# Cross-attention strips by way of DRAM, reciprocals over 16 slots, steps written out

## The edit

The two parts of each operand are stored to new DRAM tensors, four transfers of 256 KB a tile, and each strip of all four heads is then loaded from there by one transfer, six of 256 KB a tile. A tile's parts are stored two steps ahead and its strips loaded one step ahead; `hi` and `lo` are free once they are stored. The eight reciprocal pieces go to every second of the 16 slots, `rsum` has two buffers, the row statistics move to slots 2, 4 and 8, ScalarE's split of the queries to slot 11, and GpSimd does its second subtraction before it scales. `straight` writes all steps out, without a loop.

```diff
...
+def straight(step, steps, rounds, tail):
+
+    for k in range(steps * rounds):
+        step(k // steps, k % steps, first=k < steps, last=k >= steps * (rounds - 1))
+    for s in range(tail):
+        step(rounds, s, tail=True)
+
+
 def cross_attention(nc, sh):
...
         ssum = sb("ssum", [P, 2, E], F32)
-        rsum = sb("rsum", [P, E], F32)
+        rsum = sb("rsum", [P, 2, E], F32)
         pv = sb("pv", [P, 2, E], F32)
...
         hi_ok, lo_ok = [sem("q_hi_ready"), sem("k_hi_ready")], [sem("q_lo_ready"), sem("k_lo_ready")]
+        part_st = [[sem(f"{w}_parts_stored{i}") for i in range(2)] for w in "qk"]
         stack_ld = [[sem(f"{w}_stack_loaded{i}") for i in range(NS)] for w in "qk"]
...
         src = [sh.d_x1, sh.d_ctx]
+        parts = [sh.d_q, sh.d_k]
...
+                def store_parts(g, s):
+                    t = NS * g + s
+                    at = placed(sp, t * P)
+                    for w in (1, 0):
+                        sp.wait_ge(lo_ok[w], t + 1)
+                        for part, tile in enumerate((hi[w], lo[w])):
+                            sp.dma_start(parts[w][part][bass.ds(at, P), :], tile[:, s % 2, :].bitcast(F32)).then_inc(
+                                part_st[w][s % 2], 16)
+
                 def strips(g, s):
...
                     t = NS * g + s
-                    for w in range(2):
-                        sp.wait_ge(lo_ok[w], t + 1)
+                    at = placed(sp, t * P)
+                    for w in (1, 0):
+                        sp.wait_ge(part_st[w][s % 2], 2 * landed((g, s), 2))
                         for c in range(PARTS):
-                            part = lo[w] if c == LOW[w] else hi[w]
-                            for h in range(HH):
-                                sp.dma_start(stack[w][XD * c:XD * (c + 1), s, h, :].bitcast(F32),
-                                             part[XD * h:XD * (h + 1), s % 2, :].bitcast(F32)).then_inc(
-                                    stack_ld[w][s], 16)
+                            of = parts[w][int(c == LOW[w])][bass.ds(at, P), :].rearrange("(h p) e -> p h e", p=XD)
+                            sp.dma_start(stack[w][XD * c:XD * (c + 1), s, :, :].bitcast(F32), of).then_inc(
+                                stack_ld[w][s], 16)
...
                     if not tail:
+                        if not (last and s + 1 >= NS):
+                            strips(*ahead(g, s, 1))
                         if not (last and s + 3 >= NS):
...
                     if not tail and not (last and s + 2 >= NS):
-                        strips(*ahead(g, s, 2))
+                        store_parts(*ahead(g, s, 2))
...
                 load_rows(0, 1, False)
+                store_parts(0, 0)
                 strips(0, 0)
+                store_parts(0, 1)
                 load_rows(0, 2)
-                strips(0, 1)
-                walk(sp, step, NS, ROUNDS, 4)
+                straight(step, NS, ROUNDS, 4)
                 for i in range(2):
...
                     if not (isinstance(g, int) and g == 0 and s < 2):
-                        pool.wait_ge(stack_ld[w][(s - 2) % NS], 16 * PARTS * HH * (g + (s - 2) // NS + 1))
+                        pool.wait_ge(part_st[w][s % 2], 2 * landed((g, s - 2), 2))
                     pool.tensor_tensor(lo[w][:, s % 2, :], rows[w][:, s % 2, :], hi[w][:, s % 2, :].bitcast(F32),
...
                     pool.wait_ge(pv_rd, k - 2)
-                    if known(first, s, 5):
+                    if k >= 5:
                         g5, s5 = back(g, s, 5, NS)
                         pool.wait_ge(o_st[p3], landed((g5, s5), 2))
-                    pool.tensor_tensor(o[:, p3, :], pv[:, p3, :], rsum[:, :], ALU.mult).then_inc(scaled_ok, 1)
+                    pool.tensor_tensor(o[:, p3, :], pv[:, p3, :], rsum[:, p3, :], ALU.mult).then_inc(scaled_ok, 1)
                     pool.wait_ge(scaled_ok, k - 2)
...
                         invert(*ahead(g, s, 2))
+                    if more:
+                        low(0, *ahead(g, s, 2))
                     if known(first, s, 3) and not (tail and s >= 3):
                         scale(g, s, k, first)
-                    if more:
-                        low(0, *ahead(g, s, 2))
...
                     low(0, 0, s)
-                walk(pool, step, NS, ROUNDS, 3)
+                straight(step, NS, ROUNDS, 3)
...
             def _(pe):
...
                         for w in range(2):
-                            pe.wait_ge(stack_ld[w][s], 16 * PARTS * HH * (g + 1))
+                            pe.wait_ge(stack_ld[w][s], 16 * PARTS * (g + 1))
                     if m >= 2 or known(first, s, 1):
...
-                walk(pe, step, NS, ROUNDS, 2)
+                straight(step, NS, ROUNDS, 2)
...
             def _(act):
...
                     if not (isinstance(g, int) and g == 0 and s < 2):
-                        act.wait_ge(stack_ld[w][(s - 2) % NS], 16 * PARTS * HH * (g + (s - 2) // NS + 1))
+                        act.wait_ge(part_st[w][s % 2], 2 * landed((g, s - 2), 2))
                         act.wait_ge(lo_ok[w], t - 1)
...
                                 "p j c -> p (j c)"), ACT.Copy).then_inc(nm_ok, 1)
-                        if j == 8 and more:
+                        if j == 11 and more:
                             high(0, *ahead(g, s, 2))
...
                     high(0, 0, s)
-                walk(act, step, NS, ROUNDS, 2)
+                straight(step, NS, ROUNDS, 2)
...
             def _(dve):
...
                         dve.wait_ge(sum_rd, k - 2)
-                        if known(first, s, 4):
-                            dve.wait_ge(scaled_ok, k - 3)
+                        if k >= 5:
+                            dve.wait_ge(scaled_ok, k - 4)
                     c = slice(piece * E // NREC, (piece + 1) * E // NREC)
-                    dve.reciprocal(rsum[:, c], ssum[:, (s - 3) % 2, c]).then_inc(recip_ok, 1)
+                    dve.reciprocal(rsum[:, (s - 3) % 2, c], ssum[:, (s - 3) % 2, c]).then_inc(recip_ok, 1)
...
                                 max_ok, 1)
-                        if known(first, s, 3) and not (tail and s >= 3) and m < NREC:
-                            invert(k, s, first, m)
+                        if known(first, s, 3) and not (tail and s >= 3) and m % 2:
+                            invert(k, s, first, m // 2)
                         if more:
                             t = ahead(g, s, 2)
-                            if m == 1:
+                            if m == 2:
                                 statistics(*t)
-                            if m == 2:
+                            if m == 4:
                                 aggregate(*t)
-                            if m == 3:
                                 variance(*t)
-                            if m == 6:
+                            if m == 8:
                                 normalise(*t)
...
                 dve.wait_ge(mrow_set, 1)
-                walk(dve, step, NS, ROUNDS, 3)
+                straight(step, NS, ROUNDS, 3)
...
 def experts(nc, sh):
...
         sh.d_x1 = nc.dram_tensor("x1_rows", (TOK, E), F32, kind="Internal").ap()
+        sh.d_q = [nc.dram_tensor(f"query_{part}", (TOK, E), F32, kind="Internal").ap() for part in ("hi", "lo")]
+        sh.d_k = [nc.dram_tensor(f"key_{part}", (TOK, E), F32, kind="Internal").ap() for part in ("hi", "lo")]
         sh.d_x2 = nc.dram_tensor("x2_rows", (TOK, E), F32, kind="Internal").ap()
...
```

## What the kernel has to compute

```python
def _L0_xattn_ref(q, k, v):          # 8 x 256 x 512 each
    N_HEAD = 8
    b, d, m = q.shape
    c = v.shape[1]
    h = N_HEAD
    qh = q.reshape(b * h, d // h, m)
    kh = k.reshape(b * h, d // h, -1)
    vh = v.reshape(b * h, c // h, -1)
    scale = 1.0 / jnp.sqrt(jnp.asarray(d // h, dtype=q.dtype))
    qk = jnp.einsum('bdm,bdn->bmn', qh, kh) * scale
    sm = jax.nn.softmax(qk, axis=-1)
    ret = jnp.einsum('bmn,bcn->bcm', sm, vh)
    return ret.reshape(b, c, m)
...
x = x + _L0_attn_ref(_layernorm(x, axis=-1), ...)
x = x + _L0_xattn_ref(_layernorm(x, axis=-1), ctx_2048, ctx_2048)
x = x + _L0_ffn_ref(_layernorm(x, axis=-1), ...)
```

## The kernel as it stood

| what | value |
|---|---|
| median of 3 runs | 2253.81 us |
| profiled execution: time, span | 2252.43 us, 2250.7 us |
| granted TensorE clock, mean of the span | 0.961 |
| PE, DVE, ACT, POOL busy, share of the span | 91%, 68%, 56%, 39% |
| strips into `stack_q`, `stack_k` from `hi`, us to landing | 2.6, 2.0 |
| maxima, one reduction on DVE (L1429) | 673 ns |

### Its profile

The page is one execution under the profiler, slowest core; times in us unless marked ns, Lnnn a source line. Parts: engine busy times, 40 slices in busy tenths (PEclk is TensorE's granted clock), DMA queues, the critical chain, the costliest instruction groups (busy, mean ns, idle before and its releaser), DMA issues. The chain is left out here.

```text
span 2250.7 us, 33092 instructions
## 1 busy us (share of the span) xinstructions
PE 2045.7 (91%) x9864; PEld 1550.7 (69%) x9864; DVE 1524.5 (68%) x2319; ACT 1263.8 (56%) x2501; POOL 882.8 (39%) x695
## 2 busy tenths in 40 slices
PE   5978999999999996996999999999994799997798
PEld 4866788888888874775788888788883333332577
DVE  5875677776776764783767767777772688884653
ACT  3545665665665652454765665665661367765432
POOL 1333543543543531232544544544532123321532
PEclk9998999999999998997999999999997699999899
DMA  3224221223221203224211223221211555552523
GB/s 117 73 79 147 69 70 54 63 86 96 61 74 52 61 29 109 92 75 153 83 61 45 84 61 90 92 61 53 73 33 42 161 143 153 157 148 68 177 85 103
DMA packets 187002, 198.85 MB, mean 88 GB/s; under 512 B 16736, under 2 KB 123360, under 8 KB 186912
## 3 DMA queue, kind: packets, MB, share of 16 engines
q1 hardware_dynamic: 186912, 197.77, 29.5%
HBM read 147.12 MB, written 25.43 MB: 77 GB/s over the span
## 5 line engine op out<-in xcount | busy, mean ns | idle before, releaser
L958 DVE SCALAR_TENSOR_TENSOR s_cb<-s_b_hs,convp,s_cb 128x510 f32<-128x510 f32 (+2 forms) x384 | 286.7, 747 | 360.1 <-ACT s_cb L852 342.2
L917 POOL TENSOR_TENSOR s_h_lo<-s_hf,s_h_hi 128x512 fp32r<-128x512 f32 x128 | 170.5, 1332 | 402.5 <-ACT s_h_hi L861 401.6
L852 ACT ACTIVATE s_cb<-s_b_hs,convp 128x512 f32<-128x512 f32 x128 | 99.5, 777 | 301.1 <-PE s_b_hs L182 300.5
L902 POOL TENSOR_TENSOR s_w_lo<-s_raw,s_w_hi 128x512 fp32r<-128x512 f32 x128 | 193.8, 1535 | 173.3 <-ACT s_w_hi L819 173.1
L1429 DVE TENSOR_REDUCE x_mx<-x_b_s 128x1 f32<-128x512 f32 x256 | 166.8, 673 | 66.8 <-PE x_b_s L1263 66.3
L838 ACT ACTIVATE s_lm<-s_csl,cs 128x128 f32<-128x128 f32 x512 | 200.9, 392 | 0.0
L1366 ACT ACTIVATE x_pt<-x_b_t 128x512 f32<-128x512 f32 x256 | 148.5, 598 | 83.3 <-PE x_b_t L1276 81.5
L182 PE MATMUL s_b_hs<-x_hi,s_w_hi 128*128 128x512 f32 x512 | 142.5, 401 | 35.3 <-POOL s_w_lo L902 29.7
L1263 PE MATMUL x_b_s<-x_stack_k,x_stack_q 96*128 96x512 f32 x256 | 126.6, 500 | 47.4 <-DMA x_stack_k<-x_k_hi 32.4
L754 PE MATMUL s_b_out<-s_o_hi,s_h_hi 128*128 128x512 f32 x512 | 151.8, 418 | 19.4 <-DVE acc L946 19.4
L525 DVE SCALAR_TENSOR_TENSOR b_cb<-b_pin,convp,b_cb 128x510 f32<-128x510 f32 (+2 forms) x192 | 142.8, 745 | 38.4 <-ACT b_cb L465 28.7
(11 more groups left out here) (174 smaller groups left out, 4759.6 us busy)
## 6 DMA issues: line engine op xcount, KB each, us to landing
s_raw<-in_winT SPq DMA_DIRECT2D x128, 256.0 KB, 4.1
s_csl<-decay_rows SPq DMA_DIRECT2D x128, 256.0 KB, 3.7
s_raw<-in_woutT SPq DMA_DIRECT2D x64, 256.0 KB, 4.0
cbt_rows<-b_cbt SPq DMA_DIRECT2D x16, 768.0 KB, 3.5
s_cbt<-cbt_rows SPq DMA_DIRECT2D x32, 384.0 KB, 6.0
b_raw<-in_winT SPq DMA_DIRECT2D x32, 256.0 KB, 4.2
x_stack_q<-x_q_hi SPq DMA_DIRECT2D x128, 64.0 KB, 2.6
x_stack_k<-x_k_hi SPq DMA_DIRECT2D x128, 64.0 KB, 2.0
```

What stands on the lines that cost most here:

```text
L902: pool.tensor_tensor(w, src, hi.bitcast(F32), ALU.subtract).then_inc(lo_ok, 1)
L917: pool.tensor_tensor(h_lo[:, s2 // HPG, s2 % HPG, :], hf[:, s2 % 2, :], h_hi[:, s2 // HPG, s2 % HPG, :].bitcast(F32), ALU.subtract).then_i ...
L958: dve.scalar_tensor_tensor(out=o, in0=two(b_hs[s % 2][:, :])[:, :, 0:S - d], scalar=sh.convp[:, bass.ds(j, 1), CTAPS - 1 - d], in1=o, op0= ...
```

## On the chip

New time over old: 1.0097, so slower.

The changed kernel takes 2273.82 us (median of 4 runs, 2271.71 to 2276.53) against 2252.84 us before (median of 4 runs): ratio 1.0097, 95% interval 1.0083 to 1.0111, so about 21 us slower.

A forecast was written before the change was run, and what follows sets the result against it. The prediction took SyncE's strip issues to hold back TensorE, which sets the end of the cross-attention stage. Gains of 9 us (start), 14 (pace) and 3 (reciprocals) sum to 26 us, giving 2228 us, range 2216 to 2244.

The forecast's parts named there:

- SyncE's 24 issues a tile pace the stage and hold up its start: Cross-attention: 24 issues take about 15 us of SyncE's 19.5 us a tile, so TensorE waits; ten would take about 6.
- An earlier start (9 us) and a faster pace (14 us) together 23 us: Cross-attention: first tile's transfers take about 8 us, a gain of 9; 18.5 down to 17.6 us, times 16, is 14.
- The DMA engines can carry 3.75 MB a tile, share 0.76: Cross-attention transfers: each tile moves 3.75 MB instead of 2.75; DMA share should go from 0.56 to about 0.76.
- Spreading the reciprocals gains 3 us: First eight slots of a tile: VectorE no longer delays TensorE, perhaps 0.2 us a tile, 3 us.
- scaling would move into the next tile: Reciprocals ending with slot 15 delay SyncE's output store by some 3 us; strips still land about 7 us early.
- The way to slower: DRAM trip takes so much of the DMA engines that strips come every 20.5 us: 32 us more, 2286 us; slower 0.08.

## Looking back

### Why the prediction was wrong

The main cause is a collision between VectorE and GpSimd at the end of every tile. Eight reciprocals spread to every second slot end with slot 15; the last one releases GpSimd's scaling (1.28 and 1.31 us, then a subtraction of 1.26 us) just as VectorE runs five small operations that turn the tile's maxima into rows. Three of these went from 0.18, 0.19 and 0.20 us to means of 1.10, 1.00 and 0.83 us, 37.6 us over 16 tiles (46.8 against 9.2), because they end only when the GpSimd operation beside them ends. TensorE can't go on until the next maxima are read. Holding GpSimd until the five are done, with all else of the change kept, took the kernel from 2273.82 to 2236.81 us: 37.0 us. Moving only the reciprocals back to the first eight slots gave 2237.72 us, with the first of the five still held (0.58 us on average, against 0.20 before). So some 15 us gained elsewhere and 37 us lost here make the 21 us by which the kernel became slower.

The Trainium skill, page "SBUF — State Buffer", section "Who interferes with whom", says that VectorE and GpSimd share one pair of SBUF ports under an exclusive lock, held for a whole instruction, so that the later of two operations that both need it waits for the whole of the other. It names VectorE operations with two SBUF inputs, beside a GpSimd operation that reads SBUF, and casts in a mode that takes both ports. The trace agrees: two operations with two SBUF inputs and one cast, 0.2 us each alone, last 1.1 to 1.3 us, and end about 0.05 us after GpSimd's; whether the cast ran in such a mode no run shows.

Point by point:

- **SyncE's 24 issues a tile pace the stage and hold up its start: right in kind.** The prediction held that SyncE, with 24 strip issues a tile, was slower than TensorE. With four stores and six loads in their place it has about 9 us to spare in a tile. From the first load of rows to the first maxima took 25.7 us before (1721.6 to 1747.3) and 18.3 after (1717.9 to 1736.1): 7.4 us gained, where 9 were forecast. With GpSimd held, and so the collision removed, an undisturbed tile takes 17.65 us, as forecast (17.6).
- **An earlier start (9 us) and a faster pace (14 us) together 23 us: too much.** The kernel with the reciprocals back in the first eight slots is 13.9 us faster than the old kernel with written-out steps; the one with GpSimd held is 15.0 us faster than the old kernel (2251.82 to 2236.81). From its first to its last maxima matmul the stage took 296.1 us before (1747.3 to 2043.4) and 284.5 with GpSimd held (1743.0 to 2027.5), so the pace gave 11.6 us; with the 7.4 us of the start the stage is 19.0 us shorter, though in that execution it began 3.1 us later (1724.7 against 1721.6). The prediction took all 16 tiles at 17.6 us and put the long early ones down to SyncE; three early tiles still took 19.3, 21.3 and 19.6 us with GpSimd held. The maxima of each of the first four are followed by a fill of 1.76 us on VectorE, behind which TensorE waited 1.69 us in one tile; no run shows how much of the excess is the fill's.
- **The DMA engines can carry 3.75 MB a tile, share 0.76: right.** With GpSimd held it was 0.82, 0.76, 0.87 and 0.70 in four windows of 25 us, where TensorE was busy for 24.92 to 24.96 us. Only at the start were they nearly full (0.99 and 0.96 in the windows from 1740 to 1790).
- **Spreading the reciprocals gains 3 us: this step failed.** It counted VectorE's time in the first eight slots and not what the reciprocals' end sets off. The 3 us themselves do not show: an undisturbed tile takes 17.65 us with the reciprocals spread and GpSimd held, and 17.67 us in the old kernel with written-out steps and early reciprocals. The prediction saw that scaling would move into the next tile, but followed that only to SyncE's store. The store did come late, about 3 us into the next tile (1896.99, maxima done at 1894.13), without cost. What moved with it was GpSimd's 3.85 us of work, onto VectorE's five small operations that TensorE waits for. The term was 37 us lost, not 3 gained.
- **The way to slower was the wrong one.** Strips that come only every 20.5 us, because the trip by DRAM fills the DMA engines, were named; tiles did take 20.3 us in the middle of the stage, but TensorE waited for strips only once, before the first maxima.

A part of the loss is the clock. From one tile's maxima to the next the changed kernel took 20.3 us where the granted clock was 1.00 (1853.54 to 1873.83), and 22.8 us where it was 0.85 (1894.13 to 1916.94): after a stop of 2.59 us there TensorE ran at the lower of its two levels (1.2 of 2.4 GHz; granted clock 0.50 from 1898.86 to 1904.86), and eight matmuls of sums took 1.94 us instead of 1.06. With GpSimd held the windows from 1865 to 1965 show 1.00. So the stop at a tile's end sometimes cost up to 2.5 us more in the clock.

### What to carry to other kernels

Before moving work to a later slot, ask which engine its end releases and what the others do at that moment. In this kernel large GpSimd operations belong beside VectorE operations that read PSUM, not beside short ones on SBUF that the critical engine waits for. When small operations in a trace are suddenly several times as long, compare their ends with those of the neighbour engine.

### What the runs showed of the hardware

- Not every VectorE operation is held. With the scaling held, a reciprocal of 128x64 from SBUF to SBUF that began at 1892.34 took 0.54 us, as ever, within a GpSimd operation from 1891.72 to 1892.99, and two maxima from PSUM took 1.29 us beside GpSimd with the reciprocals back in the first eight slots.
- Being late costs: in the changed kernel a CAST that began with a GpSimd operation at 1875.36 took 0.21 us, while one of the same shape that began 0.12 us after one took 1.20 us.
- In the middle of the stage a strip transfer of 256 KB from DRAM issues in 0.43 to 0.46 us, where one of 64 KB within SBUF took 0.62 us; so the ten larger transfers cost SyncE less than the 24 small ones.
